# Top layers of the last 16 rows: layer 1 split around the last sum, layer 2 with the rows stationary, the output weighed and added up on VectorE

## The diff under test

For the last 16 rows, layer 1 first does its dense and tower-row-0 passes for all four blocks, each in a PSUM bank of its own, and then the four passes with tower row 1. The output layer of the first 240 rows moves behind them. Layer 2 has the rows stationary: 16 rows of `act1` as weights, the 256 columns of `wt2` moving, with the bias added by a matmul of a row of ones. VectorE then takes the larger of zero and the sums, multiplies by layer 3's weights and adds up each row. The output is stored in two transfers, 240 words from one partition and one word from each of 16 partitions. Two small loads and a memset of 16 words are added early.

```diff
-        top1_bank = (acc0[:, 0:ROWS], acc0[:, ROWS:2 * ROWS], spare[:, 0:ROWS], spare[:, ROWS:2 * ROWS])
+        top1_bank = ((acc0[:, 0:ROWS], acc0[:, ROWS:2 * ROWS], spare[:, 0:ROWS], spare[:, ROWS:2 * ROWS]),
+                     (acc0[:, 0:ROWS], spare[:, 0:ROWS], z_own[:, 0, 0:ROWS], z_own[:, 1, 0:ROWS]))
...
+        top2_rows = top2_bank[0][end_rows, :]
...
+                                     (wt3_rows, t["Wt3"].rearrange("r o -> o r").to_broadcast([TILE_ROWS[LAST], TOP2])),
+                                     (bt2_row, t["bt2"].rearrange("(o r) -> o r", o=1))):
...
+            first = TOP_PARTS[0]
             sp.wait_ge(y_copied, 1)
-            sp.dma_start(t["out"], y_row[:, :]).then_inc(y_stored, 16)
-            sp.wait_ge(y_stored, 16)
+            sp.dma_start(t["out"][:, first], y_row[:, first]).then_inc(y_stored, 16)
+            sp.wait_ge(end_summed, 1)
+                sp.dma_start(t["out"][:, TOP_PARTS[1]].rearrange("o r -> r o"), y_end[:, :]).then_inc(y_stored, 16)
+            sp.wait_ge(y_stored, 16 * 2)
...
+            dve.wait_ge(end_made, 1)
+            dve.wait_ge(sums[1], TILES)
+            weighted = direct2[end_rows, 0:TOP2]
+            nc.vector.scalar_tensor_tensor(weighted, top2_rows, 0.0, wt3_rows, op0=ALU.max, op1=ALU.mult
+                                           ).then_inc(end_weighted, 1)
+            dve.wait_ge(end_weighted, 1)
+            nc.vector.tensor_reduce(y_end[:, :], weighted, AX.X, ALU.add).then_inc(end_summed, 1)
...
-            def top_layer1(part):
+            def top_layer1(part, first=0, last=2):
...
-                    for i, (w, x, summed) in enumerate(passes):
+                    for i, (w, x, summed) in enumerate(passes[first:last + 1], start=first):
...
+            def end_layer2():
+
+                pe.wait_ge(ones_made, 1)
+                pe.wait_ge(top2_out, TOP2 // P)
+                nc.tensor.matmul(top2_rows, ones[:, :], bt2_row, start=True, stop=False)
+                for k in range(TOP1 // P):
+                    pe.wait_ge(top1_out, TOP1 // P + k + 1)
+                    ins = nc.tensor.matmul(top2_rows, act1[:, k, TOP_PARTS[1]], wt2[:, k, :],
+                                           start=False, stop=(k == TOP1 // P - 1))
+                ins.then_inc(end_made, 1)
...
+            top_layer1(1, last=1)
+            top_layer1(1, first=2)
             top_layer3(0)
-            top_layer1(1)
-            top_layer2(1)
-            top_layer3(1)
+            end_layer2()
...
             top1_relu(1)
-            top2_relu(1)
-            act.wait_ge(y_made, len(TOP_PARTS))
-            nc.scalar.activation(y_row[:, :], y_bank, ACT.Copy).then_inc(y_copied, 1)
+            act.wait_ge(y_made, 1)
+            nc.scalar.activation(y_row[:, TOP_PARTS[0]], y_bank[:, TOP_PARTS[0]], ACT.Copy).then_inc(y_copied, 1)
```

More of the change, by code:

```diff
@@ L264, in build @@
         tower = sb("tower", [P, 2, ROWS])
+        ones = sb("ones", [1, TILE_ROWS[LAST]])
+        y_end = sb("y_end", [TILE_ROWS[LAST], 1])
         def chunk_rows(words):
@@ L275, in build @@
         w0_mirror = chunk_rows(stage0[:, PAIR_CHUNKS * P:2 * PAIR_CHUNKS * P])
-        at = np.cumsum([0, 2 * TOP1, TOP1 // P * TOP2, TOP1, ROWS, TOP1 // P * ROWS, TOP2 // P * ROWS, ROWS]).tolist()
+        at = np.cumsum([0, 2 * TOP1, TOP1 // P * TOP2, TOP1, ROWS, TOP1 // P * ROWS, TOP2 // P * ROWS, ROWS, TOP2,
+                        TOP2]).tolist()
         assert at[-1] <= X_SLOTS * TILE
@@ L286, in build @@
         y_row = top[0:1, at[6]:at[7]]
+        end_rows = slice(0, TILE_ROWS[LAST])
+        wt3_rows = top[end_rows, at[7]:at[8]]
+        bt2_row = top[0:1, at[8]:at[9]]
         bank = [ctx.enter_context(nc.psum_tensor(f"bank{i}", [P, TILE], F32)) for i in range(6)]
@@ L332, in build @@
         y_made = sem("y_made")
+        ones_made = sem("ones_made")
+        end_made = sem("end_layer2_made")
+        end_weighted = sem("end_weighted")
+        end_summed = sem("end_summed")
         y_copied = sem("y_copied")
@@ L475, in load_top @@
                                      (bt1, t["bt1"].rearrange("(k r) -> r k", r=P)),
-                                     (bt2, t["bt2"].rearrange("(k r) -> r k", r=P))):
+                                     (bt2, t["bt2"].rearrange("(k r) -> r k", r=P)),
+                                     (wt3_rows, t["Wt3"].rearrange("r o -> o r").to_broadcast([TILE_ROWS[LAST], TOP2])),
+                                     (bt2_row, t["bt2"].rearrange("(o r) -> o r", o=1))):
                         sp.dma_start(dst[:, :], src).then_inc(top_weights, 16)
@@ L509, in _ @@
                     load_top()
+            first = TOP_PARTS[0]
             sp.wait_ge(y_copied, 1)
-            sp.dma_start(t["out"], y_row[:, :]).then_inc(y_stored, 16)
-            sp.wait_ge(y_stored, 16)
+            sp.dma_start(t["out"][:, first], y_row[:, first]).then_inc(y_stored, 16)
+            sp.wait_ge(end_summed, 1)
+            with nc.allow_non_contiguous_dma(reason="one word per row of the last tile"):
+                sp.dma_start(t["out"][:, TOP_PARTS[1]].rearrange("o r -> r o"), y_end[:, :]).then_inc(y_stored, 16)
+            sp.wait_ge(y_stored, 16 * 2)
         @block.vector
@@ L517, in _ @@
             nc.vector.memset(w0_mirror[:, 0, :], 0.0).then_inc(pad_zero, 1)
+            nc.vector.memset(ones[:, :], 1.0).then_inc(ones_made, 1)
             dve.wait_ge(w_loaded[0], 16 * 3)
@@ L687, in contract @@
                     steps[part](*units(p)[u], final=((part, u) == order[-1]))
-            def top_layer1(part):
+            def top_layer1(part, first=0, last=2):
                 cols = TOP_PARTS[part]
-                if part:
+                if part and first == 0:
                     pe.wait_ge(top1_out, TOP1 // P)
@@ L696, in top_layer1 @@
                 for m in range(TOP1 // P):
-                    for i, (w, x, summed) in enumerate(passes):
+                    for i, (w, x, summed) in enumerate(passes[first:last + 1], start=first):
                         if summed is not None and m == 0:
                             pe.wait_ge(summed, LAST + part)
-                        ins = nc.tensor.matmul(top1_bank[m][:, cols], w[:, m * P:(m + 1) * P], x,
+                        ins = nc.tensor.matmul(top1_bank[part][m][:, cols], w[:, m * P:(m + 1) * P], x,
                                                start=(i == 0), stop=(i == len(passes) - 1))
-                    ins.then_inc(top1_made, 1)
+                    if last == len(passes) - 1:
+                        ins.then_inc(top1_made, 1)
             def top_layer2(part):
@@ L706, in top_layer2 @@
                 cols = TOP_PARTS[part]
-                if part:
-                    pe.wait_ge(top2_out, TOP2 // P)
                 for m in range(TOP2 // P):
@@ L745, in _ @@
                 else:
-                    pe.wait_ge(top_weights, 16 * 7)
+                    pe.wait_ge(top_weights, 16 * 9)
                     top_layer1(0)
@@ L818, in top1_relu @@
                 for m in range(steps):
-                    act.wait_ge(top1_made, steps * part + m // 2 * 2 + 2)
-                    nc.scalar.activation(act1[:, m, cols], top1_bank[m][:, cols], ACT.Relu,
+                    act.wait_ge(top1_made, steps * part + (m + 1 if part else m // 2 * 2 + 2))
+                    nc.scalar.activation(act1[:, m, cols], top1_bank[part][m][:, cols], ACT.Relu,
                                          bias=bt1[:, m:m + 1]).then_inc(top1_out, 1)
```

## What the kernel has to compute

```python
# e: 39 embeddings of 16 numbers per row; z: three layers of products of fields, summed over the 16 numbers
def _L0_rec_ref(x, W0, W1, W2, b0, b1, b2):
    h = x
    for i, S in enumerate([128, 128, 128]):
        out = relu(einsum('bfd,bgd,fgs->bsd', x, h, Ws[i].reshape(39, -1, S)) + bs[i][None, :, None])
        if i != 2:
            h, direct = out[:, :S // 2], out[:, S // 2:]
        else:
            direct = out
        outs.append(direct)
    return sum(concatenate(outs, axis=1), axis=-1)      # 64 + 64 + 128 = 256 numbers per row

h = concatenate([z, dense_ctx], axis=1)                 # 256 + 16
h = maximum(h @ W_top1 + b_top1, 0.0)                   # 272 x 512
h = maximum(h @ W_top2 + b_top2, 0.0)                   # 512 x 256
y = h @ W_top3                                          # 256 x 1
```

## Baseline

| | |
|---|---|
| time, median of 3 runs | 365.73 us (364.87 to 365.74) |
| the profiled execution's own time | 367.04 us |
| its span, slowest core (core 0) | 365.5 us |
| spans of cores 0 to 3 | 365.5, 364.1, 361.8, 363.0 us |
| spans of cores 4 to 7 | 356.5, 360.7, 357.8, 358.0 us |
| busy, core 0: TensorE, VectorE, ScalarE, GpSimd | 322.8, 290.0, 238.3, 259.3 us |

### One profiled run, no edit

The page is one execution under the profiler, slowest core; times in us unless marked ns, Lnnn a source line. Parts: engine busy times, 40 slices in busy tenths (PEclk is TensorE's granted clock), DMA queues, the critical chain, the costliest instruction groups (busy, mean ns, idle before and its releaser), DMA issues.

```text
span 365.5 us, 4966 instructions; the slowest of 8 cores (356.5 to 365.5 us)
## 1 busy us (share of the span) xinstructions
PE 322.8 (88%) x1201; PEld 216.9 (59%) x1201; DVE 290.0 (79%) x308; ACT 238.3 (65%) x359; POOL 259.3 (71%) x181
## 2 busy tenths in 40 slices
PE   0065198889999999999999999999999998999997
PEld 0043086756656656665666566566666665569786
DVE  0421199799999999999999999999999997956800
ACT  0620556974997599659966985699479946944721
POOL 4777058889899989998998888696848473843410
PEclk9995579999999999999999999999999999699996
DMA  6855499899489397928583767456730600000000
GB/s 188 213 79 134 121 188 218 176 178 194 101 184 213 56 254 173 190 46 180 116 184 44 182 135 161 96 130 144 146 90 27 143 0 2 0 1 3 0 0 2
DMA packets 22945, 42.89 MB, mean 117 GB/s; under 512 B 15445, under 2 KB 17710, under 8 KB 20818
## 3 DMA queue, kind: packets, MB, share of 16 engines
q1 hardware_dynamic: 17590, 38.29, 47.6%
q10 hardware_dynamic: 2767, 3.62, 3.5%
q0 software_dynamic: 2560, 0.66, 2.8%
HBM read 41.89 MB, written 0.97 MB: 117 GB/s over the span
## 4 chain that ended last, share of the span: by engine, by line
PE 78%; issue 6%; DMA 6%; SPq 4%; ACT 4%; POOL 1%; DVE 1%; ACTq 0%; DVEq 0%; POOLq 0%
PE bank L677 32%; PE bank L666 28%; PE bank L654 14%; DMA x_pairs<-x_rows 3%; PE bank L700 3%; DMA embedding_rows<-in_tables,table_row 2%; ACT bank L797 2%; PE bank L713 2%; SPq L460 2%; SPq L466 1%; ACT z_hi_pool L776 1%; SPq L454 1%; ACT z_hi_own L776 1%; DMA ids_and_starts<-in_ids_and_starts 1%; POOL embedding_rows L412 1%
## 5 line engine op out<-in xcount | busy, mean ns | idle before, releaser
L375 POOL TENSOR_TENSOR z_lo_pool<-z_pool,z_hi_pool 128x1024 fp32r<-128x1024 f32 (+4 forms) x96 | 182.1, 1903 | 57.6 <-ACT z_hi_pool L776 47.1
L677 PE MATMUL bank<-z_full,w_full 128*128 128x512 f32 (+6 forms) x318 | 132.8, 554 | 0.0
L776 ACT ACTIVATE z_hi_pool<-z_pool 128x1024 fp32r<-128x1024 f32 (+4 forms) x98 | 82.6, 859 | 55.8 <-DVE z_pool L579 50.8
L797 ACT ACTIVATE bank<-bank,b 32x512 f32<-32x512 f32 (+1 forms) x135 | 80.5, 596 | 36.1 <-remote 17.6
L412 POOL DMA_INDIRECT embedding_rows<-in_tables,table_row x80 | 76.6, 958 | 29.5 <-DVE z_lo_pool L375 12.9
L677 PEld LDWEIGHTS bank<-z_full,w_full 128*128 128x128 f32 (+3 forms) x318 | 60.5, 193 | 45.2 <-issue 40.3
L579 DVE TENSOR_TENSOR z_pool<-x_wide,bank 128x1024 f32<-128x1024 f32 (+2 forms) x90 | 83.6, 953 | 4.4 <-ACT bank L797 3.3
L666 PE MATMUL bank<-z_hi_pool,w_hi 128*128 128x512 f32 (+5 forms) x169 | 72.4, 433 | 4.4 <-ACT z_hi_pool L776 4.2
L579 DVE TENSOR_TENSOR z_full<-x_wide,bank 128x1536 f32<-128x1536 f32 (+5 forms) x45 | 70.6, 1570 | 0.7 <-PE bank L677 0.7
L666 PE MATMUL bank<-z_hi_pool,w_lo 128*128 128x512 f32 (+5 forms) x169 | 63.2, 378 | 0.0
L654 PE MATMUL bank<-z_lo_pool,w_hi 128*128 128x512 f32 (+5 forms) x169 | 60.8, 428 | 0.5 <-POOL z_lo_pool L375 0.5
(11 more groups left out here) (39 smaller groups left out, 165.3 us busy)
## 6 DMA issues: line engine op xcount, KB each, us to landing
x_wide<-x_rows SPq DMA_DIRECT2D x28, 640.0 KB
x_pairs<-x_rows SPq DMA_DIRECT2D x21, 390.0 KB
x_pairs<-x_rows SPq DMA_DIRECT2D x21, 156.0 KB
top<-in_W ACTq DMA_DIRECT2D x2, 1280.0 KB
x_base<-x_rows SPq DMA_DIRECT2D x21, 78.0 KB
embedding_rows<-in_tables,table_row POOLq DMA_INDIRECT x80
x_wide<-x_rows SPq DMA_DIRECT2D x4, 320.0 KB
x_pairs<-x_rows SPq DMA_DIRECT2D x6, 195.0 KB
```

What stands on the lines that cost most here:

```text
L375: eng.tensor_tensor(lo[r], z_of(kind, n)[r, m, cols], hi[r].bitcast(F32), ALU.subtract).then_inc(lo_made[kind], 1)
L677: ins = nc.tensor.matmul(acc[:, cols], w_of, z_full[r, n % FULL_RING, c - c0, cols], start=(c == 0), stop=(final and c == c1 - 1))
L776: nc.scalar.activation(z_hi[kind][r, n % HI_RING[kind], m, 0:COLS[j]], z_of(kind, n)[r, m, 0:COLS[j]], ACT.Copy).then_inc(hi_made[kind], 1)
L797: nc.scalar.activation(h[q * QUARTER:(q + 1) * QUARTER, cols], acc[src, cols], ACT.Relu, bias=bias[src, :]).then_inc(done, 1)
```

## A guess before measuring

TensorE alone was taken to set the end after the last contraction at 354.50 us. Savings of 1.6 plus 0.3 less 0.2 gave some 1.7 us on core 0, taken as 1.2 for the median: 364.5 us, range 363.2 to 366.9.

## Measured

New time over old: 1.0061, so slower.

The changed kernel is slower. Over 23 runs of each, the median is 369.37 us against 367.40 for the kernel before, and the ratio of the two is 1.0061 with a 95% interval of 1.0033 to 1.0089. (Some runs have a die at a lower clock; the ratio leaves them out.) The profiled run took 367.95 us, with a span of 366.3 us on core 3, the slowest; cores 0 to 3 took 364.5, 366.1, 366.1 and 366.3 us, cores 4 to 7 362.1, 359.9, 362.4 and 362.8.

What follows compares the result with a forecast made beforehand.

Steps and rivals of the forecast that it cites:

- layer 3 at 0.90 us and layer 2 at 2.16: After layer 1 of the last rows: layer 3 of the first rows to 358.9 us, then ten 256-column instructions to about 361.1.
- The saving of 1.6 us: End of layer 2 on core 0: about 361.1 us after the change against 362.68 before, the largest term of the gain.
- Loads of weights would lose little by the clock: Old layer 2 on core 0: weight loads hardly slower at 1.2 GHz, as it took 3.43 us; streaming 256 columns takes double.
- the 0.7 that was named: Saving in us on a core without a clock drop before layer 2's end, as core 1 nearly; its layer 2 was shorter.
- The clock as the doubt: TensorE's clock at the kernel's end: fell from 2.4 to 1.2 GHz near 358.3 us on core 0, about 359.9 on core 1.
- the way to the other side: Slower case, chance of slower 0.24: 16-column passes pull the clock down by 358.3 us; layers 3 and 2 take twice 3.1 us.
- the 366.8 us named for this case: Kernel's end if the clock is down by 358.3 us on the slowest core and layers 3 and 2 take double.
- Layer 1 starts at once and takes 3.5 us: Layer 1 of the last rows: starts at 354.50 us without waiting for the last sum; 24 instructions of 0.145 us end near 358.0.
- VectorE's output and the store: After layer 2: VectorE's two operations with hand-overs about 1.1 us against 1.41; the store of 16 single words 0.2 more.

## Review

### Why the prediction was wrong

It forecast 364.5 us from 365.73, a gain of 1.2 us. The kernel lost 0.61% (0.33 to 0.89%), some 2.2 us.

**The main cause.** Layer 3 of the first 240 rows, 0.90 us of wide streaming, stood between the last contraction and the passes with 16 moving columns. The change puts it behind them. With it in front TensorE kept 2.4 GHz for 5.5 us after the last contraction, on the mean of the cores; with it behind the clock fell to 1.2 GHz after 2.0 to 3.0 us on seven of eight cores. Moving that one line in the kernel before made it 1.25% slower (0.81 to 1.68%), and moving it back in the changed kernel cut the tail, the time from the last contraction to the end, from 12.9 to 10.5 us, where the kernel before has 9.9.

**The step that failed: layer 3 at 0.90 us and layer 2 at 2.16, both at full clock, behind layer 1.** Layer 3 did cover the ReLUs of the last rows, but at half the clock it took 1.69 us, and its old place was not free to give up. The row of ones that adds the bias and layer 2 took 0.96 and 3.54 us, where the same instructions took 0.53 and 1.84 with the clock up (in the kernel with 256 moving columns in layer 1, on a core whose clock held). The three together cost 6.19 us; at full clock they cost 3.27, and the forecast had 3.06.

**The saving of 1.6 us was a difference of clocks.** The sum set rows of core 0 that ran at 1.2 GHz (the end of layer 1's 3.84 us and all of layer 2's 3.43) against new work at 2.4 GHz (3.5 and 2.16 us), though it placed the new layer 2 at 358.9 to 361.1 us, behind the moment (358.3) at which this core's clock had fallen. Core 4 of the kernel before has the old work at 2.4 GHz, but for the last 0.2 us of layer 2:

```profile
348.15 3.47 PE bank L700 x24
351.63 0.45 PE bank L713 x4
...
352.14 1.52 PE bank L713 x12
```

At one clock layer 1 takes the same before and after (3.47 and 3.48 us), and the new layer 2 is dearer: 0.53 + 1.84 = 2.37 us against 2.04 for the old one, which with its weights stationary takes sixteen instructions of 16 moving columns. At 1.2 GHz it is 4.50 against 3.54. So the new form had nothing to gain at either clock. Put into the old order, together with VectorE's output and the two stores, it left the time where it was (ratio 1.0007, 0.9968 to 1.0047), with a tail of 10.5 us against 9.9.

**Loads of weights would lose little by the clock.** This was read from the 3.43 us of layer 2 on core 0, with no row at full clock beside it, though the prediction itself calls layer 2 shorter on core 1. They lose much: 3.54 us at 1.2 GHz against 2.04, a factor of 1.7, where the new form has 1.9. On core 1 the old layer 2 took 2.57 us; with this the sum gives a saving of 0.5 us there, and not the 0.7 that was named.

**The clock as the doubt.** The prediction named the clock as the way to the other side, and that is the way it went. But it held the early fall for a trait of the slowest core (3.8 us after the contraction) and the late fall of another (5.6 us) for what the change would leave alone. The moment depended on the order: the early fall became the rule on seven of eight cores. The price was also too low, as layer 1's last eight instructions slowed down too (0.85 us for four instead of 0.45). And the 366.8 us named for this case is the end of core 0's span, which was 365.5 before: a loss of 1.3 us, which makes 367.0 when added to the time of 365.73, outside the range that was given.

**Layer 1 starts at once and takes 3.5 us.** This held where the clock did: on core 1 of the changed kernel it took 1.29 + 1.29 + 0.45 + 0.45 = 3.48 us. On core 3 it took 4.20. The wait for the last sum is gone, but in the old order layer 3 had covered it. The split is worth something only with layer 3 behind: the kernel before with that line moved has a tail of 13.2 us, and with the split of layer 1 in addition it has 12.2.

**VectorE's output and the store.** Layer 2's end to the issue of the store was put at 1.1 us and took 364.69 - 363.52 = 1.17, against 1.41 before. The store of 16 words took 366.3 - 364.69 = 1.6 us to the end of the span against 1.4, the 0.2 more that was allowed. Both held, and they cancel each other.

What stays open is why 0.9 us of layer 3 in front puts the fall of the clock off by some 2.7 us. It is not the weights with 16 rows: with those passes later the clock fell after 2.1 to 3.0 us on seven cores all the same. The number of moving columns has a part in it, but not all of it: with 256 columns in layer 1 the clock held on five of eight cores and fell on three, though it then came back before layer 2.

### What to carry to other kernels

At the end of a kernel, where TensorE goes over to small matmuls, read the granted clock stretch by stretch on every core before moving work: here 0.9 us of wide streaming held it for the work behind, which the chain of waits does not tell. Price the old and the new form of a matmul at the same clock, and at both: a row taken at 1.2 GHz set against an estimate at 2.4 shows a saving that is not there. And when a change has several parts, moving a single line in the old kernel can show more than undoing the new one.

### What the runs showed of the hardware that was not expected

The clock fell while TensorE was busy without a gap: on core 3 of the changed kernel it was busy 1.00 of each 1.00 us from 353 to 357, and the granted clock went from 1.00 to 0.50 within. (Busy means that an instruction is under way; these have 16 moving columns each.) On this core it stayed there through 3.50 us of 3.50 busy with 256 moving columns and 16 stationary ones; on core 2 it came back within that stream, at 362.8 us. The Trainium skill, "TensorE: Matmul & The Clock Gate", Part 1 (the HAM clock gate), says that the clock is set by how busy the engine has been recently and gives idleness as what brings the low state; the fall itself agrees with two states, 1.2 and 2.4 GHz, but here no idle stretch preceded it, and the measurement decides.

With 256 moving columns in layer 1 and full clock, an instruction took 0.31 us where weights of 16 and of 128 rows alternate (2.51 for eight), and 0.21 where all have 128 rows (0.86 for four). What makes the difference was not varied by itself.
